# A seventh small embedding table: one-hot matmuls in odd tiles, gathers in even ones

## The diff under test

Field 9 joins the six looked-up tables, but only for odd tiles. In even tiles it is gathered as before, so an odd tile gathers 19 fields and an even one 20. The table of field 9 is loaded and cut into parts in the startup with the others. The lookup for an odd tile has 66 matmuls in place of 56, the one-hot comparison for the 1250-row tables covers five fields in place of four, and DVE adds the parts of one more field.

```diff
-LOOKUP, LR = {1: 1000, 5: 1000, 2: 1250, 3: 1250, 4: 1250, 7: 1250}, 125
+LOOKUP, LR = {1: 1000, 5: 1000, 2: 1250, 3: 1250, 4: 1250, 7: 1250, 9: 1250}, 125
+ODD_ONLY = 9
...
-def same_size(rows):
-    return [f for f in LOOKUP if LOOKUP[f] == rows]
+def fields_of(u):
+    return [f for f in LOOKUP if u or f != ODD_ONLY]
+
+
+def same_size(rows, u):
+    return [f for f in fields_of(u) if LOOKUP[f] == rows]
...
-        def gathered(lo, hi):
-            return [f for f in range(lo, hi) if f not in LOOKUP]
+        def gathered(lo, hi, u):
+            return [f for f in range(lo, hi) if f not in fields_of(u)]
...
             def load_lookup_ids(t, u):
-                sp.dma_start(ids_sb[u][:], ids_lookup[bass.ds(t, 1)].broadcast_to([P, NL, P])
+                n = len(fields_of(u))
+                sp.dma_start(ids_sb[u][:, 0:n, :], ids_lookup[bass.ds(t, 1), 0:n].broadcast_to([P, n, P])
                              ).then_inc(s_lids[u], 16)
...
-                    for f in range(lo, hi) if every else gathered(lo, hi):
+                    for f in range(lo, hi) if every else gathered(lo, hi, u):
                         pool.indirect_dma_start(
...
-            def lookup(t, copied=None, first=False):
+            def lookup(t, u, copied=None, first=False):
...
-                for f in (*RUN, *(f for f in LOOKUP if f not in RUN)):
+                for f in (*RUN, *(f for f in fields_of(u) if f not in RUN)):
...
-                lookup(t + 1, (s_h1c, M1 * g))
+                lookup(t + 1, 1, (s_h1c, M1 * g))
...
-                lookup(t + 1, (s_h2c, M2 * g))
+                lookup(t + 1, 0, (s_h2c, M2 * g))
...
-            lookup(1, first=True)
+            lookup(1, 1, first=True)
...
-            lookup(2)
+            lookup(2, 0)
...
-                fields, n, r = same_size(size), size // LR, ROW0[size]
+                fields, n, r = same_size(size, u), size // LR, ROW0[size]
...
-                    for f in (f for f in LOOKUP if f not in RUN):
+                    for f in (f for f in fields_of(u) if f not in RUN):
                         ins = dve.tensor_reduce(E[u][:, f * K:(f + 1) * K],
...
-                extra = NL if u == 0 and lo == C else 0
-                dve.wait_ge(s_emb[u][n], 16 * (len(gathered(lo, hi)) * (g + 1) + extra))
+                extra = len(fields_of(0)) if u == 0 and lo == C else 0
+                dve.wait_ge(s_emb[u][n], 16 * (len(gathered(lo, hi, u)) * (g + 1) + extra))
```

## The computation

```python
e = jnp.stack([tbl_0[ids[:, 0]], ..., tbl_25[ids[:, 25]]], axis=1)      # 2048 x 26 x 32
x1 = jnp.einsum('bik,bjk,hij->bhk', e, e, W1) + b1[None, :, None]        # 128 maps
x2 = jnp.einsum('bik,bjk,hij->bhk', x1, e, W2) + b2[None, :, None]       # 128 maps
z = jnp.sum(jnp.concatenate([x1, x2], axis=1), axis=-1)                  # 2048 x 256
h = jnp.concatenate([z, dense_ctx], axis=1)
h = jnp.maximum(h @ W_top1 + b_top1, 0.0)
h = jnp.maximum(h @ W_top2 + b_top2, 0.0)
y = h @ W_top3
```

## Where the time went without the edit

| What | Before |
|---|---|
| time, median of 3 runs | 468.77 us (468.41 to 469.72) |
| profiled execution | 467.3 us, span 465.5 us |
| busy: PE, PEld, DVE, ACT, POOL | 449.9, 430.8, 319.8, 306.9, 316.8 us |
| PE waiting for block-diagonal operands (L843) | 6.7 us in 2 waits |
| granted TensorE clock | 0.83 in 40 to 60 us, 0.93 in 80 to 106 us, 1.00 in every 26 us stretch from 106 to 444 us |
| chain that ended last | PE 78%, POOL 13%, issue 4% |

### One profiled run, no edit

The page is one execution under the profiler, slowest core; times in us unless marked ns, Lnnn a source line. Parts: engine busy times, 40 slices in busy tenths (PEclk is TensorE's granted clock), DMA queues, the critical chain, the costliest instruction groups (busy, mean ns, idle before and its releaser), DMA issues.

```text
span 465.5 us, 11498 instructions
## 1 busy us (share of the span) xinstructions
PE 449.9 (97%) x4496; PEld 430.8 (93%) x4496; DVE 319.8 (69%) x438; ACT 306.9 (66%) x797; POOL 316.8 (68%) x330
## 2 busy tenths in 40 slices
PE   5997999979999999999999999999999999999997
PEld 4877999969999999999999999999999999999996
DVE  4559979594959496877969495949688695946000
ACT  4679477657667675858576666768585766677552
POOL 5777777777777777777777777777777777770000
PEclk9999799989999999999999999999999999999999
DMA  9831021201212020201111020202010121000000
GB/s 208 222 81 30 13 56 15 56 13 18 51 16 56 13 54 14 54 14 30 38 19 47 13 55 13 54 13 54 13 51 16 21 47 16 17 14 11 1 9 0
DMA packets 27223, 17.85 MB, mean 38 GB/s; under 512 B 11497, under 2 KB 24896, under 8 KB 27200
## 3 DMA queue, kind: packets, MB, share of 16 engines
q1 hardware_dynamic: 14544, 11.97, 9.5%
q0 software_dynamic: 10432, 5.36, 8.1%
q10 hardware_dynamic: 2224, 0.21, 0.4%
HBM read 15.71 MB, written 0.01 MB: 34 GB/s over the span
## 4 chain that ended last, share of the span: by engine, by line
PE 78%; POOL 13%; issue 4%; DVE 2%; DMA 1%; ACT 1%; ACTq 0%; POOLq 0%
PE bank L599 22%; PE bank L630 22%; PE bank L585 13%; POOL embedding_sb L513 13%; PE bank L613 7%; PE bank L658 6%; PE bank L648 3%; PE bank L649 3%; PE bank L666 1%; PE bank L650 1%; DMA idx_all_sb<-ids 1%; DVE products_sb L1017 1%; DVE products_sb L1010 0%; DMA embedding_sb<-tbl,idx_all_sb 0%; ACT blockdiag_sb L843 0%
## 5 line engine op out<-in xcount | busy, mean ns | idle before, releaser
L513 POOL DMA_INDIRECT embedding_sb<-tbl,idx_all_sb x326 | 316.6, 971 | 102.6 <-issue 99.0
L630 PE MATMUL bank<-sums_sb,shared_sb 128*128 128x128 f32 x1024 | 118.2, 276 | 0.0
L630 PEld LDWEIGHTS bank<-sums_sb,shared_sb 128*128 128x128 f32 x1024 | 115.6, 192 | 2.6 <-issue 2.6
L970 DVE TENSOR_TENSOR one_hot_sb<-lookup_ids_sb,bank 125x2048 bf16<-125x2048 int32 (+1 forms) x30 | 115.2, 3880 | 0.0
L828 ACT ACTIVATE sums_sb<-bank 128x432 f32<-128x432 f32 x128 | 67.9, 530 | 52.1 <-PE bank L599 50.0
L599 PE MATMUL bank<-blockdiag_sb,products_sb 128*128 128x108 f32 x512 | 67.5, 287 | 0.0
L599 PE MATMUL bank<-blockdiag_sb,shared_sb 128*128 128x108 f32 x512 | 64.5, 279 | 0.0
L599 PEld LDWEIGHTS bank<-blockdiag_sb,products_sb 128*128 128x128 f32 x512 | 62.7, 200 | 0.0
L599 PEld LDWEIGHTS bank<-blockdiag_sb,shared_sb 128*128 128x128 f32 x512 | 59.7, 192 | 0.0
L1002 DVE STREAM_TRANSPOSE shared_sb<-embedding_sb 128x256 f32<-128x256 f32 (+1 forms) x24 | 17.0, 708 | 49.8 <-DMA embedding_sb<-tbl,idx_all_sb 48.9
L585 PEld LDWEIGHTS bank<-blockdiag_sb,products_sb 128*80 128x80 f32 x512 | 41.8, 157 | 8.7 <-issue 7.1
(11 more groups left out here) (92 smaller groups left out, 487.7 us busy)
## 6 DMA issues: line engine op xcount, KB each, us to landing
lookup_ids_sb<-ids_lookup SPq DMA_DIRECT2D x15, 384.0 KB, 3.6
embedding_sb<-tbl,idx_all_sb POOLq DMA_INDIRECT x326, 2.4
w_top_sb<-w_top_in SPq DMA_DIRECT2D x2, 512.0 KB, 7.9
sums_sb<-gram_sb SPq DMA_DIRECT2D x64, 16.0 KB
sums_sb<-w2t SPq DMA_DIRECT2D x1, 640.0 KB
blockdiag_sb<-tbl SPq DMA_DIRECT2D x4, 156.2 KB
sums_sb<-w2t SPq DMA_DIRECT2D x1, 512.0 KB, 7.3
sums_sb<-gram_sb SPq DMA_DIRECT2D x32, 8.0 KB
```

What stands on the lines that cost most here:

```text
L513: pool.indirect_dma_start(out=E[u][:, f * K:(f + 1) * K], out_offset=None, in_=tables[f], in_offset=bass.IndirectOffsetOnAxis(ap=idx_all[: ...
L630: mm = pe.matmul(z, V[rows, s, :], T[rows, s, COLS[u]], start=n in (0, Z2_SLABS), stop=n in (Z2_SLABS - 1, NS - 1))
L970: dve.tensor_tensor(one_hot[:, c:c + m * n, :].rearrange("p (f c) b -> p f c b", f=m), ids_sb[u][0:LR, i:i + m, :].unsqueeze(2).broadcast_ ...
```

## Measured

The changed kernel is slower. Its median is 471.22 us (469.71 to 474.63, 20 runs), that of the kernel before, taken beside it, 469.56 us (466.75 to 471.50). These two medians lie 1.66 us apart. It is larger than the medians say because six of the 20 runs of the changed kernel took 473.6 us or more, above the slowest of the kernel before. The profiled execution took 469.71 us, the fastest of its runs.

What follows compares the result with a forecast made beforehand. The prediction took TensorE to bound the kernel from tile 2 on and GpSimd's gathers before it. Its terms, 3.0 - 1.1 - 1.7, gave about +0.2 us: 469.0 us, range 467.4 to 470.8.

Steps and rivals of the forecast that it cites:

- this term: In the seven odd tiles from 3 to 15, ten more lookup matmuls each, about 0.43 us a tile, lengthen TensorE's path: +3.0 us.
- an earlier start of tile 2: At tile 2, the 3.07 us wait is eaten from both ends and the tile starts about 1.1 us sooner.
- Off the path: In odd tiles, gathers lost (about 1.28 us each) and longer VectorE one-hot work (about 1.4 us) don't change the time.
- The gather saved in tile 1: Before tile 2, where GpSimd's gathers set the path, one gather less makes tile 2's operands ready 1.25 us sooner.
- The startup chain: In the startup, longer roundings and subtractions start tile 0 about 1.6 us later; TensorE ends tile 1 about 2.0 us later.
- The clock: After tile 2's start, the clock stays up without the wait before it, saving about 1.7 us.
- The way to a slower end that was named: Before tile 2, a wait remains and the clock falls, or startup outgrows its casts; only the gather's 1.25 us returns: 470.6 us.

## Review

### Why the prediction was wrong

The main cause of the measured 2.6 us: seven odd tiles each do ten more lookup matmuls on a TensorE that never waits there. They cost 2.97 us in the trace, and with nine of the ten taken out the ratio to the kernel before went from 1.0056 to 0.9985 (468.2 us), with all else of the change in place. The prediction had this term right (+3.0 us), though the row that it rests on, 38.2 us for 840 lookup matmuls in the kernel before, gives 0.455 us for a tile and 3.2 us in all; the 0.43 us that it used is what was measured. What it had wrong is that nearly all of it would come back at the front: 1.1 us by an earlier start of tile 2 and 1.7 us by the clock.

- **Off the path.** It was said that the gathers saved in later tiles and VectorE's longer one-hot work bring or cost nothing. Right: after tile 2 TensorE never waits for operands in either kernel, and the run at 468.2 us still had the longer VectorE work.
- **The gather saved in tile 1.** The step that failed is "the operands of tile 2 are ready 1.25 us sooner", by which tile 2 was to start 1.1 us sooner; in the profile it started 0.90 us later (97.85 in place of 96.95 us). By itself it holds: the kernel before with that one gather left out started tile 2 1.20 us sooner, and kept the clock up besides (465.4 us, ratio 0.9929). But the changed kernel also lengthens two subtractions on VectorE from 2.02 to 2.35 us, and GpSimd's gathers beside them lost 3.05 us in place of 1.77. That 1.28 us cancels the saved gather, and the gather that starts tile 2's operands began at 84.99 us, not sooner than 84.77. Its landing took 0.18 us longer, and the last gather of tile 2, which landed only after 4.80 us, held VectorE another 0.53 us; the prediction had no term for a longer landing. The prediction priced the longer subtractions on VectorE and ScalarE alone, and took a gather to cost the same wherever it stands, although the trace of the kernel before had gathers of 1.63 us beside a subtraction of 2.02.
- **The test of that.** The longer startup alone, with no lookup of the new table, cost 1.8 us (ratio 1.0038). The changed kernel with each subtraction cut into four pieces lost only 0.53 us at the gathers, and took 468.3 us, ratio 0.9985, about 3.3 us less, which is the size of the gain that was counted on (1.1 + 1.7 us). The kernel before gains from the same cut (ratio 0.9953), so the hold-up is no property of the change; the change made it longer. These are times. How the cut gains them is not shown: in neither kernel's profile with the cut does tile 2 start sooner than in the kernel before (97.64 and 97.23 us against 96.95), since gathers beside earlier copies on VectorE lost up to 2 us more in these executions and TensorE reached tile 2 later. What both have is no wait, or one of 0.17 us, before tile 2, and a clock that stays up there.
- **The startup chain.** Tile 0 was to start 1.6 us later. It started 2.84 us later in the profile (50.33 against 47.49 us). From the first rounding of ScalarE on, the chain grew by 1.49 us, as sized; the other 1.35 us lies ahead of that rounding, which began at 27.99 us in place of 26.64, and is not the change's: in two other profiles with the same longer table it began at 26.32 us, and in one with the shorter table at 27.88. So TensorE was through tile 1 at 96.76 us in place of 93.88, 2.88 us later and not 2.0, and in this execution tile 2 could not have started more than 0.19 us sooner than before, however early its operands were.
- **The clock.** It was to stay up at tile 2 because the wait before it would vanish. In the profile it did: the wait was 1.09 us, and the clock 1.00 from 92 to 106 us against 0.88. But the profile is the fastest execution of the changed kernel. Only 4 of its 20 runs have that profile's mean clock of 0.993; the others have 0.989 or less, and 0.989 is that of the profile of the kernel before. In the changed kernel with the subtractions cut, 9 of 12 runs have 0.992 or 0.993. The mean doesn't say where the clock fell: with the nine matmuls out it was 0.985 in a profile whose clock stayed up at tile 2 and had fallen for longer at tile 0. A fall at tile 2 can also cost twice what the prediction allowed: with the lower parts of the table not split off, tile 3's lookup began 19.25 us after tile 2 in an execution of 472.6 us, against 17.63 us with the fall in the kernel before and 15.99 us without one. Whether the six slowest runs of the changed kernel, 473.6 to 474.6 us, are of this kind is not shown, for no profile shows one of them.

The measured 471.2 us lay above the range of 467.4 to 470.8 us. The way to a slower end that was named, a startup longer than its casts with the clock still falling, points the right way; it still counted on the saved gather's 1.25 us, and so gave only 470.6 us.

The Trainium skill, in "SBUF — State Buffer", section "Who interferes with whom", says: "A DVE instruction with two SBUF inputs contends with a GpSimd instruction that reads SBUF". These traces agree in that both inputs of the subtraction lie in SBUF, as do the row numbers of a gather (idx_all_sb), and a gather that began soon after its start ended 0.82 us after its end; beside a product of 2.29 us with one input in a bank of PSUM, the gathers took 0.94 and 0.95 us. The same section of the Trainium skill infers that such an instruction would not hold up the issue of a DMA by GpSimd; here it did, and the measurement decides.

What stays open is how the 2.6 us divide between executions. The parts by themselves (matmuls +3.0, longer startup +1.8, one gather less -3.3) add to 1.5 us, not 2.6. The intervals are wide enough for that, but the gains at the front also need not add: tile 2 starts when both its operands and TensorE are ready. In the profile of the changed kernel the operands came last, by 1.09 us; with the subtractions cut TensorE did.

### What to carry to other kernels

When an engine that gathers without a pause sets the start of the pipeline, look at what its neighbours run beside it: a longer instruction on VectorE can cost the gathers more than it costs VectorE. Read that from the durations of the gathers one by one in the startup, not from their mean. And work moved from an engine with slack to the one that never waits is paid in full in each tile, while what it frees pays only once, at the front.

### What the runs showed of the hardware

- A gather that starts beside a VectorE subtraction with both inputs in SBUF is held until 0.82 us after the subtraction's end: in the changed kernel 31.34 + 2.57 and 36.72 + 2.36 us against ends at 33.09 and 38.26 us, in the kernel before 30.33 + 1.63 us against 31.14. A gather that started 0.65 us ahead of the subtraction was not held (0.95 us at 30.09); two that started 0.30 and 0.17 us ahead took 1.21 and 1.06 us (28.82 and 33.51 us, kernel before). In four pieces of about 0.64 us, 2.56 us together, the same subtraction let the gathers pass in 0.96 to 1.29 us.
- After much the same wait of 5.1 us before tile 0, the fall of the clock was of two lengths: a granted clock of 0.79 in the mean from 46 to 62 us in the profile of the changed kernel, and 0.57 in that of the kernel with the matmuls taken out. The six slowest runs of the changed kernel, 473.6 to 474.6 us, all have a mean clock of 0.986 or less, but so do two of its quickest (469.96 and 470.09 us).
- In the changed kernel a load of 384 KB that was issued at 90.08 us stood beside a gather that had started at 90.00 us; that gather took 4.80 us to land, where 2.20 us is what the critical one took in the kernel before. That the load was the reason is not shown.
- In the eight profiles, waits of TensorE before tile 2 of 0, 0.17, 1.09, 1.20 and 2.00 us were followed by full clock (15.93 to 15.99 us from tile 2 to tile 3's lookup), and waits of 2.29, 3.07 and 3.77 us by a fall, which cost different amounts (19.25, 17.63 and 17.60 us). In the profile with 2.29 us TensorE had also waited 1.18 us in tile 1.
